# Softmax attention: reciprocals of the sums go through DRAM to all partitions and GpSimd multiplies

## The diff under test

The reciprocals are no longer widened and turned. After VectorE has made them, a DMA stores the 128 x 4 values to DRAM, and a second DMA reads all 512 into each of the 128 partitions. ScalarE copies the unnormalised result of the values from PSUM to its place in yT, and GpSimd multiplies it there in place, in two halves of 64 partitions. TensorE's next values wait for ScalarE's copy, where they waited for VectorE's product. The two DMAs that fill the slots, and the two GpSimd instructions that make their data, move to the dense experts' stage, behind its loads; their tiles are allocated earlier.

```diff
 # first_experts
+                slots = blank[2].rearrange("(k p) e -> p k e", p=P)
+                sp.wait_ge(S["fill_made"], 2)
+                sp.dma_start(slots[:, :, 0:C], blank[1][:, :].unsqueeze(1).to_broadcast(
+                    [P, slots.shape[1], C])).then_inc(blank[3], 16)
+                sp.dma_start(slots[:, :, C:ROW], blank[0][:, :].bitcast(F32).unsqueeze(2),
+                             allow_slow_non_contiguous=True).then_inc(blank[3], 16)
...
 # softmax_attention, tensor
                     if w:
-                        pe.wait_ge(y_done, w)
+                        pe.wait_ge(o_kept, w)
...
-                def turn_recips(w):
-                    pe.wait_ge(spread_done, w + 1)
-                    for long in range(2):
-                        mm = pe.transpose(ps[:, 7, (2 + long) * P:(3 + long) * P],
-                                          spread[:, w % 2, 2 * long:2 * long + 2, :].rearrange("p h c -> p (h c)"),
-                                          cst["ident"][:, :])
                     mm.then_inc(o_done, 1)
...
 # scalar
-                def keep_recips(w):
+                def keep_values(w):
                     act.wait_ge(o_done, w + 1)
-                    nc.scalar.copy(recipT[:, :], ps[:, 7, 2 * P:4 * P]).then_inc(recip_kept, 1)
+                    nc.scalar.copy(y_of(w), ps[:, 7, 0:2 * P].rearrange("p (i n t) -> p i n t", i=2,
+                                                                        n=P // TS)).then_inc(o_kept, 1)
...
 # sync
+                for w in range(W):
+                    slot = recips_dram[w % 2]
+                    if w >= 2:
+                        sp.wait_ge(y_done, 2 * (w - 1))
+                    sp.wait_ge(recip_done, w + 1)
+                    sp.dma_start(slot, inv[:, w % 2, :]).then_inc(recip_stored, 16)
+                    sp.wait_ge(recip_stored, 16 * (w + 1))
+                    sp.dma_start(recipT[:, w % 2, :, :].rearrange("c q j -> c (q j)"),
+                                 slot.rearrange("q j -> (q j)").partition_broadcast(P)).then_inc(recip_in[w % 2], 16)
...
 # gpsimd
                 for w in range(W):
-                    pool.wait_ge(recip_done, w + 1)
-                    nc.gpsimd.tensor_copy(spread[:, w % 2, :, :], inv[:, w % 2, :].unsqueeze(2).to_broadcast(
-                        [P, 4, AD])).then_inc(spread_done, 1)
+                    pool.wait_ge(recip_in[w % 2], 16 * (w // 2 + 1))
+                    pool.wait_ge(o_kept, w + 1)
+                    for h in range(2):
+                        rows = slice(AD * h, AD * h + AD)
+                        shares = recipT[rows, w % 2, :, h:4:2].rearrange("c (n t) i -> c i n t", n=P // TS)
+                        nc.gpsimd.tensor_tensor(y_of(w)[rows], y_of(w)[rows], shares, ALU.mult).then_inc(y_done, 1)
...
 # vector
+                    if w >= 2:
+                        dve.wait_ge(recip_stored, 16 * (w - 1))
                     nc.vector.reciprocal(inv[:, w % 2, :], total[:, w % 2, :]).then_inc(recip_done, 1)
-                    if w:
-                        divide(w - 1)
```

More of the change, by code:

```diff
@@ L1049, with first_experts @@
 F0_WIDTHS = [128] * 4 + [256] * 4
-def first_experts(nc, ctx, cst, ps, res, xT, weights, loads):
+def first_experts(nc, ctx, cst, ps, res, xT, weights, loads, blank):
     w1, w2, wr = weights
@@ L1063, in sb @@
             return own.enter_context(nc.sbuf_tensor("e_" + n, shape, dt))
-        names = ("order_made wr_in w_in late_in centred0 squared0 summed0 rooted0 inverted0 done0 turned0 kept0 logits scored weighed "
+        names = ("fill_made order_made wr_in w_in late_in centred0 squared0 summed0 rooted0 inverted0 done0 turned0 kept0 logits scored weighed "
                  "centred1 squared1 summed1 rooted1 inverted1 done1 turned1 kept1 up relu_done rect_v rect_a rect_g down added "
@@ L1263, in _ @@
                 ch = Chain(pool, S["pool_chain"])
+                nc.gpsimd.iota(blank[0][:, :], pattern=[[P, blank[0].shape[1]]], base=TOP * NT * P,
+                               channel_multiplier=1).then_inc(S["fill_made"], 1)
+                nc.gpsimd.memset(blank[1][:, :], 0.0).then_inc(S["fill_made"], 1)
                 ch.step(nc.gpsimd.iota(order_i[:, :], pattern=[[-1, NE]], base=NE, channel_multiplier=0))
@@ L1405, in softmax_attention, with y_of @@
         nmax, total, inv = sb("nmax", [P, 2, 4]), sb("total", [P, 2, 4]), sb("inv", [P, 2, 4])
-        spread = sb("spread", [P, 2, 4, AD])
-        recipT = sb("recipT", [P, 2 * P])
+        recipT = sb("recipT", [P, 2, P, 4])
+        recips_dram = nc.dram_tensor("recips_dram", (2, P, 4), F32).ap()
         x_row = xT[:, :].rearrange("c (n b t) -> c b n t", b=B, t=TS)
         y_row = yT[:, :, :].rearrange("c m (i n b t) -> c m b i n t", b=B, t=TS, n=P // TS)
-        fill_made, filled = sem("fill_made"), sem("filled")
+        filled = blank[3]
         lat_done, lat_kept, piece_done, piece_kept_a, piece_kept_v = (sem(n) for n in (
             "lat_done", "lat_kept", "piece_done", "piece_kept_a", "piece_kept_v"))
[L1413 to L1417, removed]
+        s_done, max_done, exp_done, recip_done, recip_stored, t_done, t_kept_a, t_kept_v, o_done, o_kept, y_done = (
+            sem(n) for n in ("s_done", "max_done", "exp_done", "recip_done", "recip_stored", "t_done", "t_kept_a",
+                             "t_kept_v", "o_done", "o_kept", "y_done"))
+        recip_in = [sem("recip_in0"), sem("recip_in1")]
+        every = [filled, lat_done, lat_kept, piece_done, piece_kept_a, piece_kept_v, s_done, max_done, exp_done, recip_done,
+                 recip_stored, t_done, t_kept_a, t_kept_v, o_done, o_kept, y_done] + recip_in
         units = [(hp, b, k) for hp in range(NP) for b in range(B) for k in range(TT // 2)]
         W, PW = len(units), B * TT // 2
+        def y_of(w):
+            hp, b, k = units[w]
+            return y_row[:, hp, b, k:TT - k:TT - 1 - 2 * k, :, :]
         def tile_of(w, long):
@@ L1555, in values @@
                                 cols = slice(AD * h, AD * h + AD)
-                                pe.matmul(ps[cols, 7, long * P:(long + 1) * P], lhsT=v[:, f, b * TT + j, cols],
-                                          rhs=probT[:, at_probT(w, long, h * n + j), :], start=(j == 0), stop=(j == n - 1),
-                                          skip_group_check=True)
-                def turn_recips(w):
-                    pe.wait_ge(spread_done, w + 1)
-                    for long in range(2):
-                        mm = pe.transpose(ps[:, 7, (2 + long) * P:(3 + long) * P],
-                                          spread[:, w % 2, 2 * long:2 * long + 2, :].rearrange("p h c -> p (h c)"),
-                                          cst["ident"][:, :])
+                                mm = pe.matmul(ps[cols, 7, long * P:(long + 1) * P], lhsT=v[:, f, b * TT + j, cols],
+                                          rhs=probT[:, at_probT(w, long, h * n + j), :], start=(j == 0),
+                                               stop=(j == n - 1), skip_group_check=True)
                     mm.then_inc(o_done, 1)
@@ L1590, in _ @@
                         values(w - 1)
-                        turn_recips(w - 1)
                     pieces = slot_pieces(w)
@@ L1600, in _ @@
                 values(W - 1)
-                turn_recips(W - 1)
             @block.scalar
@@ L1633, in _ @@
                     if w:
-                        keep_recips(w - 1)
+                        keep_values(w - 1)
                     hp = w // PW
@@ L1644, in _ @@
                                 "p (j t) -> p j t", t=P)).then_inc(t_kept_a, 1)
-                keep_recips(W - 1)
+                keep_values(W - 1)
             @block.sync
             def _(sp):
[L1649 to L1654, removed]
+                for w in range(W):
[7 more added lines that the diff above has]
+                                 slot.rearrange("q j -> (q j)").partition_broadcast(P)).then_inc(recip_in[w % 2], 16)
+                for slot in range(2):
+                    sp.wait_ge(recip_in[slot], 16 * (W // 2))
                 sp.wait_ge(filled, 32)
@@ L1658, in _ @@
             def _(pool):
-                nc.gpsimd.iota(blank[0][:, :], pattern=[[P, blank[0].shape[1]]], base=TOP * NT * P,
-                               channel_multiplier=1).then_inc(fill_made, 1)
-                nc.gpsimd.memset(blank[1][:, :], 0.0).then_inc(fill_made, 1)
                 for w in range(W):
-                    pool.wait_ge(recip_done, w + 1)
-                    nc.gpsimd.tensor_copy(spread[:, w % 2, :, :], inv[:, w % 2, :].unsqueeze(2).to_broadcast(
-                        [P, 4, AD])).then_inc(spread_done, 1)
+                    pool.wait_ge(recip_in[w % 2], 16 * (w // 2 + 1))
[4 more added lines that the diff above has]
+                        nc.gpsimd.tensor_tensor(y_of(w)[rows], y_of(w)[rows], shares, ALU.mult).then_inc(y_done, 1)
             @block.vector
@@ L1671, in keep_v @@
```

(9 more changed lines are left out.)

## What the kernel has to compute

```python
def _L1_attn_ref(x, w_kv_down, w_kv_up, w_q, w_out):
    kv = (x @ w_kv_down) @ w_kv_up
    k, v = kv[..., :HD], kv[..., HD:]
    q = (x @ w_q)
    ...
    att = jnp.einsum('bqhd,bkhd->bhqk', q, k) * scale
    att = jnp.where(causal, att, -jnp.inf)
    att = jax.nn.softmax(att, axis=-1)
    y = jnp.einsum('bhqk,bkhd->bqhd', att, v)
    return y.reshape(Bx, Tx, HD) @ w_out

x = _layernorm(x + _L0_attn_ref(...))
x = _layernorm(x + _L0_ffn_ref(...))
x = _layernorm(x + _L1_attn_ref(...))
x = _layernorm(x + _L1_ffn_ref(...))
```

## The kernel as it stood

| what | value |
|---|---|
| median of 3 runs | 1935.91 us |
| profiled execution | 1919.19 us, span 1917.1 us |
| PE, DVE, ACT, POOL busy over the span | 89%, 71%, 52%, 32% |
| PE, DVE, ACT busy in 1400 to 1500 us, inside attention | 99.65, 66.56, 60.51 of 100 us |
| DMA that fills the slots, 9216 KB, issue to landing | 59.3 us |
| DMA that spreads rows from DRAM in the first stage (rr<-rates_dram), median to landing | 4.5 us |

### One profiled run, no edit

One profiled execution on the slowest core, in us unless ns is written; L12 is line 12 of the kernel. 1 busy time (PEld: TensorE's weight loads), 2 busy tenths in 40 slices (PEclk: granted clock), 3 DMA queues, 4 the chain that ended last, 5 costly groups with the idle time before them and its releaser, 6 DMA issues. The chain is left out here.

```text
span 1917.1 us, 42317 instructions
## 1 busy us (share of the span) xinstructions
PE 1703.5 (89%) x15702; PEld 1445.2 (75%) x15702; DVE 1362.2 (71%) x3230; ACT 1000.8 (52%) x2618; POOL 619.1 (32%) x975
## 2 busy tenths in 40 slices
PE   4599999899999999999988598999999999998895
PEld 3477778787877778877876365688888888888794
DVE  4688777877788777877775475566666666664777
ACT  2355555555555555565543354556566656652353
POOL 6455345543555335543451122000000000001653
PEclk9799999999999999999988799999999999999898
DMA  6212331323222332323320200990000000003232
GB/s 216 59 51 65 75 86 49 68 59 85 65 56 65 75 87 46 74 67 75 83 50 23 90 1 5 183 14 2 2 2 2 1 2 1 2 2 107 65 93 76
DMA packets 150338, 106.78 MB, mean 56 GB/s; under 512 B 34132, under 2 KB 138648, under 8 KB 149240
## 3 DMA queue, kind: packets, MB, share of 16 engines
q1 hardware_dynamic: 147640, 98.95, 23.7%
q0 software_dynamic: 2496, 5.13, 0.8%
HBM read 86.06 MB, written 17.99 MB: 54 GB/s over the span
## 5 line engine op out<-in xcount | busy, mean ns | idle before, releaser
L593 POOL TENSOR_TENSOR kfull<-kt,pair_rows 128x512 f32<-128x512 f32 x128 | 143.6, 1122 | 517.2 <-ACT kt L381 513.5
L361 PE MATMUL ps<-xT,taps 128*128 128x128 f32 x2048 | 276.8, 278 | 0.1
L853 ACT COPY wt<-ps 32x128 f32<-32x128 f32 x512 | 131.7, 257 | 263.9 <-PE ps L748 256.9
L361 PEld LDWEIGHTS ps<-xT,taps 128*128 128x128 f32 x2048 | 258.7, 196 | 7.6 <-issue 7.2
L1687 DVE TENSOR_REDUCE b_nmax<-ps 128x1 f32<-128x128 f32 (+7 forms) x256 | 180.6, 752 | 72.9 <-PE ps L1524 72.9
L896 DVE TENSOR_TENSOR prod<-ps,mt 128x128 f32<-128x128 f32 x512 | 147.4, 288 | 78.6 <-PE ps L759 62.7
L748 PE MATMUL ps<-ident,w 128*128 128x128 f32 x512 | 162.9, 318 | 34.6 <-ACT wt L853 18.5
L1664 POOL COPY b_spread<-b_inv 128x256 f32<-128x256 f32 x64 | 25.8, 402 | 513.2 <-DVE b_inv L1690 513.2
L899 DVE TENSOR_REDUCE w<-prod 128x32 f32<-128x128 f32 x512 | 146.5, 286 | 17.5
L748 PEld LDWEIGHTS ps<-ident,w 128*128 128x128 f32 x512 | 88.1, 172 | 84.9 <-DVE w L899 73.6
L1616 ACT ACTIVATE b_prob_long<-ps,b_nmax 128x1024 f32<-128x1024 f32 (+3 forms) x128 | 121.4, 953 | 55.7 <-DVE b_nmax L1687 55.7
(11 more groups left out here) (308 smaller groups left out, 3843.2 us busy)
## 6 DMA issues: line engine op xcount, KB each, us to landing
decay<-ends_dram SPq DMA_DIRECT2D x256, 128.0 KB, 5.5
gn<-near_dram SPq DMA_DIRECT2D x32, 384.0 KB, 6.9
slots_dram<-zero SPq DMA_DIRECT2D x1, 9216.0 KB, 59.3
rr<-rates_dram SPq DMA_DIRECT2D x32, 256.0 KB, 4.5
sq<-rstd_dram SPq DMA_DIRECT2D x16, 512.0 KB, 3.6
wtap<-in_taps SPq DMA_DIRECT2D x4, 1024.0 KB, 11.2
f_w<-in_f_w SPq DMA_DIRECT2D x2, 2048.0 KB, 10.4
s_xb<-slots_dram SPq DMA_DIRECT2D x46, 64.5 KB, 1.8
```

The source lines that it names most:

```text
L361: mm = pe.matmul(part, lhsT=taps[:, tap, t * P:(t + 1) * P], rhs=xT[:, :, columns(at_next) - LOOK + tap:columns(at_next) - LOOK + tap + TS ...
L593: nc.gpsimd.tensor_tensor(kfull[:, n % 4, :, :], kt[:, n % 2, :].unsqueeze(1).to_broadcast([P, G, P]), cst["pair_rows"][:, :].unsqueeze(2) ...
L853: nc.scalar.copy(wt[rows, b, :], ps[rows, 2, 0:P]).then_inc(wt_kept[b], 1)
```

## Timing with the edit

The edit hardly moved the run time (-0.3%).

The kernel after takes 1930.04 us (median of 8 runs, 1924.72 to 1931.43), the kernel before 1935.82 us (8 runs, 1929.53 to 1938.54). The ratio is 0.997 with a 95% interval of 0.9958 to 0.9982, so the change wins 5.8 us, 3.5 to 8.1 by the interval. Forecast were 1920.5 us, 15.4 us less.

The account below looks back on a forecast made before the run. TensorE was taken to bound the attention stage, busy 99.64 of 100 us. From 1935.9 us, 17.3 came off for the transposes and 2 were added (1 for waits, 1 for the end): about 1920.5 us, between 1912 and 1931.

Parts of the forecast that it names:

- the distance from their start to the start of the piece behind them: Attention stage, TensorE's queue: removing two transposes per unit saves 0.27 us each unit, 17.3 us over 64 units.
- VectorE loses a product of 0.43 us, which lets its copies of the turned probabilities start a little earlier: Attention units, VectorE: losing the 0.43 us product starts its copies slightly earlier; mostly off the path, no gain in the sum.
- At the end, two GpSimd products replace transpose, copy and product: up to 1 us more.: End of the attention stage: the last unit's new finish costs up to 1 us, added to the forecast time.
- GpSimd's product of half height: Attention units, GpSimd: two such products replace a 0.40 us copy, estimated 0.4 to 0.6 us each, in about 8 us.
- have a whole unit before GpSimd wants them: Attention units: the two reciprocal DMAs have a whole unit's time, against 4.5 us for such a spread in the table.
- one microsecond had been taken off for waits in the units with k = 0: Attention units with k = 0: late exponentials nearly use up 0.3 us slack, so 1 us of the gain becomes waits.
- GpSimd's products and the DMAs slow nobody beside them: Attention stage, strongest slower case: GpSimd's products slow VectorE or DMAs delay GpSimd, 0.4 us a unit, about 1945 us; slower: 0.06.
- the two DMAs that fill the slots cost the stage in front nothing: Dense experts' stage: the slot fill moves behind loads where engines don't wait for it, costing zero.

## Review

### Why the prediction was wrong

It named the right bound and direction, but its sum was over two and a half times what was measured: 15.4 us forecast, 5.8 measured. The main cause is that the two transposes that were taken out of each unit are worth half of what they were priced at, 8.65 us where 17.3 were forecast, and the next is that the last unit's longer way through DMA and GpSimd stands bare at the end of the stage.

**The transposes were priced by "the distance from their start to the start of the piece behind them", 0.27 us a unit, 17.3 us over 64 units.** This is the step that failed. With the transposes alone taken out of 62 of the 64 units of the kernel before, and no reciprocals sent through DRAM, the stage got 8.65 us shorter and the kernel went from 1938.74 to 1930.46 us. In a unit with a piece, the way from values to transposes of the probabilities shrank by 0.17 us. The other 0.10 us changed its owner: the first weight load behind the values starts behind a gap of 0.17 us, and the matmul's record starts with it, whichever instruction it is. The transposes had stood there, and the load of the piece behind them ran under them; without them the piece stands there, and the distance from piece to transposes grows from 0.86 to 0.96 us. Why the gap is there the trace doesn't show; it puts it down to no wait. The weight loads of before gave the right price: in all 54 units with a piece from 1228 to 1680 us the piece's load started 0.16 to 0.18 us behind the first load of the transposes. The price was also put on eight units with no piece behind the transposes. There the transposes were worth almost nothing: taken out alone, they shortened four such units from 29.91 to 29.70 us, because TensorE mostly waited for VectorE's copies there, and in one unit of four for the exponentials.

**"VectorE loses a product of 0.43 us, which lets its copies of the turned probabilities start a little earlier", counted as nothing.** It was worth about 2.3 us by the traces, all of it in those eight units: four of them take 28.64 us in the changed kernel, where the copies no longer stand behind the product. No run took the product away alone, so this share is read from the traces. The stage itself gained 11.2 us in all, 523.43 to 512.26.

**"At the end, two GpSimd products replace transpose, copy and product: up to 1 us more."** The end cost 2.3 us: from the last values to the next stage's first projection 6.4 us instead of 4.1. Two terms were mis-sized. GpSimd's product of half height was estimated at 0.4 to 0.6 us from a copy of 0.40 and took 0.86, so the pair takes 1.77 where VectorE's product took 0.42: 1.35 us. And that the DMAs "have a whole unit before GpSimd wants them" holds for 63 units and not for the last, behind which no scores come. There the DMA that spreads the reciprocals is issued at 1726.42 and GpSimd starts at 1729.94, 1.63 us behind the start of ScalarE's copy, where VectorE's product had started 0.41 behind it: 1.22 us. In the whole stage this is the only unit in which GpSimd waited for that DMA. Against these stand 0.4 us, since ScalarE no longer waits for the two transposes. With only the last unit finished in the old way the hand-over was 4.2 us again and the kernel took 1927.71 us against 1938.74.

**The clock behind the end was not in the sum.** TensorE was idle for 4.3 us at the hand-over (1.6 before), and in the first 4 us of the last stage its granted clock was 0.60 of 2.4 GHz, a mix of the levels 1.2 and 2.4; the 96 projections' loads took 12.4 us instead of 10.8. With 30 transposes that nobody reads put into the gap the clock was 1.00 and the loads took 10.8 again, so the idle time is the cause of the slow start. Whether it costs the kernel 1.6 us is not settled. With those transposes the third block of the last stage's projections started no earlier, 23.9 us behind the first, at a clock of 0.69 in the 11 us ahead of it, and the kernel took 1931.47 us against 1938.74. That later drop came in every trace: with only the last unit finished in the old way the clock there was 0.69 as well and the third block 23.5 us behind, in the kernel before 0.84 and 22.3.

**What held.** The attention stage is bound by TensorE before and after, 99.65 of 100 us. In the sum one microsecond had been taken off for waits in the units with k = 0, where the exponentials end late: those units gained 0.10 us where their neighbours gained 0.17, which over the 13 of them with a piece and transposes is 1.0 us. GpSimd's products and the DMAs slow nobody beside them: VectorE's maxima have a mean of 755 ns with them and 756 without, its copies 621 and 621. That the two DMAs that fill the slots cost the stage in front nothing fits the traces: the first scores start 1213.8 us into the span, 1213.7 before. But in the four other traces, one of them of the kernel before, they start anywhere from 1213.8 to 1215.8, so a microsecond or two there would not be seen.

The sum from the traces is then 0.1 - 11.2 + 2.3 + 1.6, about -7.1 us unrounded, inside the measured interval of -8.1 to -3.5; with the unsettled 1.6 left out it would be -8.7, just outside. What lies behind the first projections of the last stage stays open: that stretch took 180.0 us in the changed kernel, 165.1 and 180.9 in two traces of the kernel before, and 183.5 to 185.9 in the three altered kernels, so a difference of 1 or 2 us there can't be assigned to anything.

### What to carry to other kernels

When an instruction is to leave a full TensorE queue, price it by the way between the two neighbours that stay, and compare matmul starts with weight-load starts: here the matmul records said 0.27 us and the loads 0.17, and 0.17 is what was saved. A route through DRAM and GpSimd that is free in the middle of a pipeline, where a whole unit hides it, is bare in the last unit: finish that one by the short route (here 6.4 us of hand-over against 4.2). And before two traces are subtracted, see by a second trace of the same kernel which stages repeat: the attention stage did to 0.02 us, the last stage differed by 16.

### What the runs showed of the hardware that was not expected

- GpSimd's product of 64 x 256 with an operand read at a stride of four elements took 860 ns, 3.4 ns a column; its dense product of 128 x 512 in the first stage takes 1121 ns (mean), 2.2 ns a column. The Trainium skill, "GPSIMD Engine Reference", section "3.1 Elementwise — side-by-side cycle accounting", has 4497 ns for 2048 columns, an estimated 2.2 a column; the mean of the dense product agrees with it, the strided one takes 1.5 times that. Whether stride or half height makes it slow was not tried.
- Transposes ran at the full clock and left it there: with 30 of them in the gap the granted clock was 1.00 while they ran and 1.00 in the 4 us behind the gap, 0.60 without them. The Trainium skill, "TensorE: Matmul & The Clock Gate", section "Part 4: PE-mode transpose", says that the full clock doesn't engage for transpose mode; this run doesn't bear that out for these f32 transposes, which the trace lists as matmuls against the identity.
- A store of 2 KB to DRAM landed in 1.4 us (median), its spread of 256 KB to 128 partitions in 3.8 (3.0 to 4.4); between the two issues lay 2.17 us in the last unit.
